# A top-k index built by one-hot products, in two column groups with the product's roles swapped

**Profile.** One profiled execution on the slowest core, in us unless ns is written; L12 is line 12 of the kernel. 1 busy time (PEld: TensorE's weight loads), 2 busy tenths in 40 slices (PEclk: granted clock), 3 DMA queues, 4 the chain that ended last, 5 costly groups with the idle time before them and its releaser, 6 DMA issues.

```text
span 614.6 us, 8361 instructions
## 1 busy us (share of the span) xinstructions
PE 464.7 (76%) x2577; PEld 358.5 (58%) x2588; DVE 435.0 (71%) x1103; ACT 254.1 (41%) x401; POOL 192.1 (31%) x156
## 2 busy tenths in 40 slices
PE   0699983879999999995000064999999999999960
PEld 0588872654555454442000062798988988988960
DVE  6599998972043999999778866987667677667310
ACT  1699994654334467663451101433133133133100
POOL 3425455003126544651100006104144154152050
PEclk9999998897999999998555555999999999999995
DMA  8950000011018579987967002001021021021010
GB/s 285 300 204 0 0 0 1 0 51 36 18 34 138 103 183 235 297 217 194 266 274 257 0 2 78 27 0 53 19 70 43 27 70 45 27 69 35 1 61 9
DMA packets 34058, 57.28 MB, mean 93 GB/s; under 512 B 3686, under 2 KB 24428, under 8 KB 33900
## 3 DMA queue, kind: packets, MB, share of 16 engines
q1 hardware_dynamic: 20588, 37.93, 17.8%
q0 software_dynamic: 13440, 18.96, 15.4%
HBM read 33.13 MB, written 23.74 MB: 93 GB/s over the span
## 4 chain that ended last, share of the span: by engine, by line
PE 45%; DVE 27%; issue 10%; DMA 9%; ACT 3%; DVEq 2%; POOL 2%; SPq 0%; ACTq 0%; POOLq 0%
PE ps L1362 17%; PE ps L1376 15%; DMA rows<-in_x 7%; PE ps L1199 6%; DVE stats L896 3%; DVE arena L919 3%; DVE vabs L829 2%; DVE qmax L868 2%; DVE stats L767 2%; PE ps L1330 2%; ACT arena L550 2%; DVE rows L887 1%; POOL out_tokens L506 1%; PE ps L1343 1%; DVE arena L1012 1%
## 5 line engine op out<-in xcount | busy, mean ns | idle before, releaser
L500 POOL DMA_INDIRECT got<-token_table,idx_get x36 | 37.1, 1029 | 182.6 <-DVE res L1145 97.7
L683 ACT ACTIVATE act_out<-ps,b_s 128x512 f32<-128x512 f32 x72 | 49.4, 688 | 90.5 <-PE ps L1362 89.8
L1199 PE MATMUL ps<-wq_s,arena 128*128 128x256 f32 x288 | 82.1, 406 | 0.7 <-ACT arena L625 0.7
L1376 PE MATMUL ps<-w_hi,hid_hi 128*128 128x256 f32 x288 | 81.4, 283 | 0.0
L1376 PE MATMUL ps<-w_lo,hid_hi 128*128 128x256 f32 x288 | 80.8, 281 | 0.0
L1376 PE MATMUL ps<-w_hi,hid_lo 128*128 128x256 f32 x288 | 80.8, 281 | 0.0
L1199 PE MATMUL ps<-wv_s,arena 128*128 128x256 f32 x288 | 71.9, 400 | 0.0
L477 POOL TENSOR_TENSOR arena<-arena 128x512 f32<-128x512 f32 x36 | 47.3, 1405 | 71.0 <-ACT arena L617 71.0
L1199 PEld LDWEIGHTS ps<-wv_s,arena 128*128 128x128 f32 x288 | 55.0, 199 | 8.4 <-issue 0.6
L1362 PE MATMUL ps<-ln_hi,w_hi 128*128 128x512 f32 x144 | 58.0, 403 | 1.2 <-ACT ln_hi L689 0.8
L1362 PE MATMUL ps<-ln_lo,w_hi 128*128 128x512 f32 x144 | 57.8, 402 | 0.0
(11 more groups left out here) (167 smaller groups left out, 893.5 us busy)
## 6 DMA issues: line engine op xcount, KB each, us to landing
token_table<-rows SPq DMA_DIRECT2D x18, 520.0 KB, 3.8
rows<-in_x SPq DMA_DIRECT2D x18, 512.0 KB, 5.1
rows<-in_x POOLq DMA_DIRECT2D x18, 512.0 KB, 8.0
out_tokens<-vabs SPq DMA_DIRECT2D x18, 512.0 KB, 6.1
arena<-in_inv_basis SPq DMA_DIRECT2D x18, 256.0 KB, 3.0
w_raw<-in_w SPq DMA_DIRECT2D x2, 1024.0 KB, 6.2
arena<-in_fwd_basis SPq DMA_DIRECT2D x1, 1242.0 KB, 7.1
got<-token_table,idx_get POOLq DMA_INDIRECT x36, 2.9
```

The source lines that it names most:

```text
L500: pool.indirect_dma_start(got[b][:, j, :], None, table[:, :], bass.IndirectOffsetOnAxis(idx_get[:, b, j:j + 1].bitcast(u32), 0)).then_inc( ...
L683: act.activation(act_out[:, t % 4, :], ps[:, 2 + t % 2, :], ACT.Gelu_apprx_tanh, bias=b1_s[:, t:t + 1]).then_inc(s5_gelu, 1)
L1199: ins = pe.matmul(o, lhs[:, h * CHUNK + j * P:h * CHUNK + (j + 1) * P], w[:, h, :], start=bias is None and h == 0, stop=h == HALVES - 1)
L1376: ins = pe.matmul(o, x[b][:, t, js], w[:, t, :], start=t == 0 and x is hid_hi and w is w2_hi, stop=last)
```

**Timings so far.**

| what | us |
|---|---|
| median of 3 runs | 614.97 (612.36 to 616.12) |
| the profiled execution, its time | 616.28 |
| its span in the trace | 614.6 |
| PE busy in the span | 464.7 (76%) |
| DVE busy | 435.0 (71%) |
| ACT busy | 254.1 (41%) |
| POOL busy | 192.1 (31%) |

**Reference program.**

```python
weights = (jnp.einsum('bsd,do->bso', x, wr) + br)[..., 0]
_, idx = jax.lax.top_k(weights, k)            # k = 4608
sel_idx = idx[:, :kk]                         # kk = 4607
sel = jnp.take_along_axis(x, sel_idx[:, :, None], axis=1)
h = jax.nn.gelu(jnp.einsum('bkd,dh->bkh', sel, w1) + b1)
y = jnp.einsum('bkh,hd->bkd', h, w2) + b2
processed = jnp.zeros_like(x).at[batch_idx, sel_idx].set(y * w_sel[..., None])
return processed + x
```

**Modification.** The columns are split in two groups of slot tiles, 12 and 24. Each has its own `oh_hi` and `oh_id`; the product has `oh_id` as the stationary operand (24 or 48 columns) and `oh_lo` as the moving one (128 columns), so that its result has slot tiles on the partitions. VectorE copies it to SBUF and TensorE transposes it back. ScalarE makes the partition-number half of `oh_id`. Five of the second group's nine blocks of products run right behind the first group, four between the first gathers' transposes; its index comes after the first chunk's `channels_low`.

```diff
+        groups = [(0, TPS), (TPS, FT)]
+        ids_flat = [words(at_, P)[0:2 * (hi - lo), :] for at_, (lo, hi) in zip((0, 128), groups)]
+        ids_bank = (1, 5)
...
 # ACT
+            for g in range(2):
+                act.wait_ge(s4_high, g + 1)
+                act.activation(oh_id[g][:, :, 1, :, :], oh_hi[g], ACT.Copy, scale=const("part")).then_inc(s4_part, 1)
             act.activation(junk[:, :], br_s[:, :], ACT.Gelu_apprx_tanh)
...
 # DVE
-            link(dve.tensor_tensor(oh_hi, each_block(FT), each_digit(hi_b, FT), ALU.is_equal))
-            dve.tensor_tensor(oh_id[:, :, 0, :, :], oh_hi, each_digit(constb("iota")[:, 0:TILES], FT), ALU.mult)
-            dve.tensor_scalar(oh_id[:, :, 1, :, :], oh_hi, const("part"), None, ALU.mult)
+            def high_digit(g):
+                lo, hi = groups[g]
+                dve.tensor_tensor(oh_hi[g], digits_from(lo, hi), each_digit(hi_b, hi - lo), ALU.is_equal).then_inc(s4_high, 1)
+                dve.wait_ge(s4_high, g + 1)
+            def tile_numbers(g):
+                lo, hi = groups[g]
+                dve.tensor_tensor(oh_id[g][:, :, 0, :, :], oh_hi[g], each_digit(constb("iota")[:, 0:TILES], hi - lo), ALU.mult).then_inc(s4_tile, 1)
+            def flat_ids(g):
+                dve.wait_ge(s4_ids, g + 1)
+                dve.tensor_copy(ids_flat[g], ps[0:2 * (groups[g][1] - groups[g][0]), ids_bank[g], 0:P]).then_inc(s4_flat, 1)
+            def indices(g):
+                lo, hi = groups[g]
+                n = hi - lo
+                dve.wait_ge(s4_turn, g + 1)
+                number, part = (ps[:, ids_bank[g], P + i * n:P + (i + 1) * n] for i in range(2))
...
+                dve.tensor_tensor(idx[:, lo:hi], a, c, ALU.add).then_inc(s4_idx, 1)
+            high_digit(0)
+            tile_numbers(0)
             for k in range(BLOCKS):
                 dve.tensor_tensor(oh_lo[:, k, :, :]...
-            dve.wait_ge(s4_ids, 1)
-            dve.tensor_copy(id_t, ps[:, 1, 0:FT])
...
+            high_digit(1)
+            flat_ids(0)
+            tile_numbers(1)
+            indices(0)
...
             rows_in(0, 0)
+            flat_ids(1)
             channels_low(0, 0)
+            indices(1)
             for i in range(4):
                 second_layer_low(i)
...
             unrouted(0, 1)
+            dve.wait_ge(s4_idx, 2)
...
 # PE
-            for k in range(BLOCKS):
-                pe.wait_ge(s4_hot, k + 1)
-                for j in range(BLOCK):
-                    ins = pe.matmul(ps[:, 1, 0:2 * FT], oh_lo[:, k, :, j], oh_id[:, k, :, :, j].rearrange("p i s -> p (i s)"), ...)
-            ins.then_inc(s4_ids, 1)
+            def ids_of(g, k):
+                n = 2 * (groups[g][1] - groups[g][0])
+                for j in range(BLOCK):
+                    ins = pe.matmul(ps[0:n, ids_bank[g], 0:P], oh_id[g][:, k, :, :, j].rearrange("p i s -> p (i s)"), oh_lo[:, k, :, j], ...)
+                if k == BLOCKS - 1:
+                    ins.then_inc(s4_ids, 1)
+            def turn_ids(g):
+                n = 2 * (groups[g][1] - groups[g][0])
+                pe.wait_ge(s4_flat, g + 1)
+                pe.transpose(ps[:, ids_bank[g], P:P + n], ids_flat[g], ident[0:n, 0:n]).then_inc(s4_turn, 1)
+            pe.wait_ge(s4_tile, 1)
+            pe.wait_ge(s4_part, 1)
+            for k in range(BLOCKS):
+                pe.wait_ge(s4_hot, k + 1)
+                ids_of(0, k)
+            turn_ids(0)
+            pe.wait_ge(s4_tile, 2)
+            pe.wait_ge(s4_part, 2)
+            for k in range(5):
+                ids_of(1, k)
...
-            transpose5(0, 0)
+            transpose5(0, 0, between=lambda j: None if j == TPC - 1 else [ids_of(1, k) for k in ((5,), (6,), (7, 8))[j]])
+            turn_ids(1)
             hidden(0, 0, range(0, 5))
```

More of the change, by code:

```diff
@@ L194, in each_digit, with digits_from @@
             return v.rearrange("p (k a t) -> p k a t", a=1, t=BLOCK).broadcast_to([P, BLOCKS, n, BLOCK])
+        def digits_from(lo, hi):
+            return digit_of[:, lo:hi, :].rearrange("p (a s) t -> p a s t", a=1).broadcast_to([P, BLOCKS, hi - lo, BLOCK])
         def each_block(n):
-            return digit_of[:, 0:n, :].rearrange("p (a s) t -> p a s t", a=1).broadcast_to([P, BLOCKS, n, BLOCK])
+            return digits_from(0, n)
         rows_by_pair = rows[:, :, :, :].rearrange("p b (i j) n -> p b i j n", j=2)
@@ L258, in layer_kernel @@
         hi_b, mid_b, low_b = (parts_b[:, i * TILES:(i + 1) * TILES] for i in range(3))
[L259 to L262, removed]
+        oh_mid, oh_lo, oh_low = (words(at_, BLOCKS, n, BLOCK, dt=bf16).rearrange("p (k s t) -> p k s t", k=BLOCKS, t=BLOCK)
+                                 for at_, n in ((128, MID), (1848, P), (10344, LOW)))
+        groups = [(0, TPS), (TPS, FT)]
+        oh_hi, oh_id = ([words(at_ + step * lo, BLOCKS, step // (TILES // 2), hi - lo, BLOCK, dt=bf16) for lo, hi in groups]
+                        for at_, step in ((6456, TILES // 2), (7752, TILES)))
+        oh_hi = [v.rearrange("p (k s t) -> p k s t", k=BLOCKS, t=BLOCK) for v in oh_hi]
+        oh_id = [v.rearrange("p (k i s t) -> p k i s t", k=BLOCKS, i=2, t=BLOCK) for v in oh_id]
+        ids_flat = [words(at_, P)[0:2 * (hi - lo), :] for at_, (lo, hi) in zip((0, 128), groups)]
+        ids_bank = (1, 5)
+        id_t = words(1300, FT)
         id_1, id_2, id_3 = (words(1640 + 40 * i, FT) for i in range(3))
@@ L321, in layer_kernel @@
         s4_hot = sem("s4_hot")
+        s4_high = sem("s4_high")
+        s4_tile = sem("s4_tile")
+        s4_part = sem("s4_part")
         s4_ids = sem("s4_ids")
+        s4_flat = sem("s4_flat")
+        s4_turn = sem("s4_turn")
         s4_idx = sem("s4_idx")
@@ L1052, in _ @@
             dve.tensor_tensor(oh_low, each_block(LOW), each_digit(low_b, LOW), ALU.is_equal)
-            link(dve.tensor_tensor(oh_hi, each_block(FT), each_digit(hi_b, FT), ALU.is_equal))
-            dve.tensor_tensor(oh_id[:, :, 0, :, :], oh_hi, each_digit(constb("iota")[:, 0:TILES], FT), ALU.mult)
-            dve.tensor_scalar(oh_id[:, :, 1, :, :], oh_hi, const("part"), None, ALU.mult)
+            def high_digit(g):
[13 more added lines that the diff above has]
+                number, part = (ps[:, ids_bank[g], P + i * n:P + (i + 1) * n] for i in range(2))
+                t, a, b, c = (v[:, lo:hi] for v in (id_t, id_1, id_2, id_3))
+                thirds = float(COLS * (P - 1))
+                dve.tensor_copy(t, number)
+                dve.tensor_scalar(a, number, float(COLS), thirds, ALU.is_ge, ALU.mult)
+                link(dve.tensor_scalar(b, number, float(2 * COLS), thirds, ALU.is_ge, ALU.mult))
+                dve.scalar_tensor_tensor(c, part, float(COLS), t, ALU.mult, ALU.add)
+                link(dve.tensor_tensor(a, a, b, ALU.add))
+                dve.tensor_tensor(idx[:, lo:hi], a, c, ALU.add).then_inc(s4_idx, 1)
+            high_digit(0)
+            tile_numbers(0)
             for k in range(BLOCKS):
@@ L1326, in _, with transpose5 @@
                 ins.then_inc(s4_tot, 1)
+            def ids_of(g, k):
+                n = 2 * (groups[g][1] - groups[g][0])
+                for j in range(BLOCK):
+                    ins = pe.matmul(ps[0:n, ids_bank[g], 0:P], oh_id[g][:, k, :, :, j].rearrange("p i s -> p (i s)"), oh_lo[:, k, :, j],
+                                    start=k == 0 and j == 0, stop=k == BLOCKS - 1 and j == BLOCK - 1)
+                if k == BLOCKS - 1:
[6 more added lines that the diff above has]
+            pe.wait_ge(s4_part, 1)
             for k in range(BLOCKS):
                 pe.wait_ge(s4_hot, k + 1)
-                for j in range(BLOCK):
-                    ins = pe.matmul(ps[:, 1, 0:2 * FT], oh_lo[:, k, :, j], oh_id[:, k, :, :, j].rearrange("p i s -> p (i s)"),
-                                    start=k == 0 and j == 0, stop=k == BLOCKS - 1 and j == BLOCK - 1)
-            ins.then_inc(s4_ids, 1)
-            def transpose5(f, b):
+                ids_of(0, k)
[4 more added lines that the diff above has]
+                ids_of(1, k)
+            def transpose5(f, b, between=lambda j: None):
                 c = THIRDS * f + b
@@ L1343, in transpose5 @@
                         ins = pe.transpose(ps[:, tr_bank(b) + h, j * P:(j + 1) * P], ln_tok[:, j, h * P:(h + 1) * P], ident)
+                    between(j)
                 ins.then_inc(s5_tr, 1)
```

**Effect.** Run time went up by 2.3%.

The changed kernel takes 628.41 us (median of 4 runs, 627.52 to 629.49) against 614.88 us: the ratio is 1.0226, with a 95% interval of 1.0197 to 1.0256. It is 13.5 us slower by the medians. The profiled execution took 628.94 us, its span is 627.3 us.

What follows compares the result with a forecast made beforehand. A VectorE-TensorE chain was taken to hold back the first gather: gains of 3.3, 1.6 and 1 us, less up to 1.5, start it about 4.4 us earlier. With up to 2 us lost at the transposes, net 4: 611.0 us, range 606.5 to 614.5.

Steps and rivals of the forecast that it cites:

- the size of a product: First 72 index products: 128 moving columns should take about 0.115 us each, 8.3 us in all against 9.9, 1.6 us less.
- the first gather: Start of the routed stage, behind the index: forecast to come about 4.4 us earlier.
- The narrower weights: Swapped index products: each loads only 24 columns of weights, set against streaming 128 columns in place of 72.
- The clock: TensorE's clock during the index products: more likely than not to rise late in them from 0.50, for another 1 us.
- The second group in front of the transposes: 32 products between the first transposes meet gaps of 0.61 us; eight take 0.9 us at half clock: up to 2 us lost.
- VectorE's work ahead of the first product: Three operations over 36 columns, about 4.4 us, shrink to about 1.1 us, taking off 3.3 us.
- ScalarE's share of it: The operation handed to ScalarE should end about when the first block of the product is ready.
- The flat copy, the transpose and the second group's tile numbers: Between product and index: about 0.6 us for copy and transpose, 1.0 us for tile numbers; gives back up to 1.5 us.
- The second index on VectorE: The second group's index adds some 1.5 us on VectorE, mostly hidden.
- a shift of the gather: TensorE is busy throughout from 400 us, so an earlier gather should move the end by about as much.
- The bad case: Swapped products keep 0.138 us, transposes lose 2.5 us, VectorE's extra 1.5 us reaches TensorE: about 616.5 us; slower given 0.05.

**Why the prediction was wrong.**

The forecast was 4 us faster, and slower by over 1% was given a chance of 0.05; the kernel became 13.5 us slower. The main cause is the rate at which TensorE reads a moving operand whose bf16 columns lie 16 bytes apart. Swapping the roles made the operand of 128 columns the moving one, and each index product took 0.231 us in place of 0.138. With the same columns laid side by side a product took 0.106 us (0.104 to 0.109 at the same clock), and with both engines on that layout the whole change ran in 614.59 us, level with the kernel before.

**The step that failed** is the size of a product: that 128 columns at half clock should take about 0.115 us, because products of 512 columns took 0.46. Those read their columns side by side (in a 4-byte type); these do not. For columns side by side the estimate was sound, as the 0.104 to 0.109 us show; and the products of 512 themselves start 0.43 us apart, which makes 0.107 us of 128 columns. The 72 products were put at 8.3 us and took 16.63: the term forecast as 1.6 us won was 6.7 us lost, and the first gather, forecast 4.4 us earlier, came 4.4 us later, counted from the threshold search. The old product already held the warning. It took 0.138 us for 72 columns, 1.9 ns a column, while the products of 512, at 0.46 us, took 0.9 ns a column at the same clock. From 72 to 128 strided columns a product grew by 0.093 us, 1.66 ns a column; contiguous, all 128 took 0.106 us, 0.82 ns a column. So the old product was largely bound by its moving columns, and swapping gave it more of them: with the same 128 columns of weights and 48 moving columns in place of 72, it took 0.097 us. The narrower weights, which the prediction set against the 128 moving columns, bought nothing: a swapped product took 0.231, 0.236 and 0.234 us with 24, 48 and 72 of them.

The Trainium skill states, in "Advanced Engine Details and Errata", section "SBUF Cachelines", that SBUF has lines of 16 bytes, that at least two hits on a line are needed to absorb its access latency, and that an access to another line each time is penalised. The runs here agree: eight bf16 are 16 bytes, so each column was on a line of its own, at 1.66 ns for each further column against 0.82 ns side by side. The Trainium skill also states, in "TensorE: Matmul & The Clock Gate", section "Wait — 56ns, not 53.3ns?", that back-to-back products of 128 columns start 106.7 ns apart at 1.2 GHz. The contiguous products agree, with 0.104 to 0.109 us at that clock.

**The clock.** That it would rise late in the products was held more likely than not. It stayed at 0.50, 1.2 GHz, through 16.7 us of strided products without a gap and through the second group's, and also in the strided products of the two runs with the roles put back and with a single group. Where the moving columns lay side by side it did rise: from 0.50 to 1.00 within the 40 products of the run in which only TensorE's reads were contiguous, and within the first 72 products of the run in which VectorE's writes were too. In the latter it fell to 0.50 again within the 40 products that followed. So the rise went with contiguous columns in these runs, but contiguous columns did not keep the clock up; what decided it stays open. The reason given, that the array "is then streaming nearly all the time", was not enough to forecast it.

**The second group in front of the transposes.** The second group's last 32 products stand between the transposes of the first gathered tiles. Up to 2 us was allowed for them, from 0.9 us for eight. Eight took 2.0 us, and the way from the first transpose to the hidden layer grew by 5.9 us. The group's first 40 products, ahead of the transposes, were not in the sum at all; they held the first transpose for another 4.1 us. Both are the pace again: with the roles put back and the split kept, the 40 took 3.87 us and were done before the first tile was ready, and the kernel took 606.88 us.

**What held.** VectorE's work ahead of the first product was forecast 3.3 us shorter and was 3.2 us shorter; ScalarE's share of it, 1.02 us, was hidden. The flat copy, the transpose and the second group's tile numbers behind the first 72 products were put at up to 1.5 us and cost 0.9. The second index on VectorE, at 395.5 to 396.4 us, left no gap on TensorE. That a shift of the gather, and with it of the hidden layer's start, moves the end by about as much held in every run: 14.4 us at the hidden layer's start gave 12.7 at the end of the same two profiled executions, and 13.5 between the medians.

**The bad case** named in the prediction, 616.5 us, let the swapped product fall back only to the old product's 0.138 us. It kept the time per product and not the time per column, and so lay 12 us too low.

Measured apart, the two halves of the change stand thus: split alone 606.88 us, swap alone 621.63 us, both 628.41 us. Not tried was a bf16 moving operand at other strides than 2 and 16 bytes, so where between the two the rate falls is open, and so is what strided products would take at the full clock.

**What to carry to other kernels.**

Before sizing a product from another, divide both by their moving columns: if the two rates differ at the same clock, look at how far apart the columns lie. Keep the operand with few columns, or the one that lies side by side, as the moving one; a layout chosen for VectorE's speed may be the slow one for TensorE, and the reverse. When roles are swapped, splitting the stationary columns no longer splits the work: each part streams all moving columns again.

**What the runs showed of the hardware.**

- A moving operand of 128 bf16 columns 16 bytes apart took 0.231 us a product at a granted clock of 0.50, and 0.104 to 0.109 us with the columns side by side.
- Weights at 16-byte steps did not show the moving operand's cost: 128 such columns were loaded for products of 24 and 48 moving columns that took 0.075 and 0.097 us each, at a granted clock of 0.50.
- A VectorE product of two bf16 operands, 1,024 elements a partition, took 0.61 us with the token columns innermost in operands and result, 1.14 us with the slots innermost (one operand broadcast along them), and 4.54 us when its writes went out at a stride of 256 bytes: more than seven times as long for the same elements.
- TensorE's granted clock stayed at its lower level (0.50) in 16.7 us of gapless products with strided columns. It rose to 1.00 during contiguous ones of the same shape in both runs that had them, and in one of these it fell back to 0.50 within 40 contiguous products; in the 2.2 us ahead of those 40, TensorE had done a single transpose of 0.24 us.
